# Fillers from a table, one guard per attention, and a new order of side steps in a four-layer attention kernel

### Which function is being tuned?

```python
# layer 0, attention (causal for the first, not for the second)
energy = jnp.einsum('bhsk,bhtk->bhst', Q, K)
lengths = jnp.sum(energy[:, :, 0, :] != 0, axis=-1)
energy = jnp.where(cols[None, None, None, :] >= lengths[:, :, None, None], -jnp.inf, energy)
if causal:
    energy = jnp.where(cols[None, :] > cols[:, None], -jnp.inf, energy)
score = jax.nn.softmax(energy / jnp.sqrt(jnp.asarray(dk, energy.dtype)), axis=-1)
out = jnp.einsum('bhst,bhtk->bhsk', score, V) * m
x1 = _layernorm(x + z, ln1_g, ln1_b)
...
# layer 1, attention (self: with a mask by target and a bias; cross: with a bias)
attn = jnp.einsum('bhqd,bhkd->bhqk', q, k) / TEMP
attn = attn + bias
if mask is not None:
    attn = jnp.where(mask[:, None, :, :], -jnp.inf, attn)
attn = jax.nn.softmax(attn, axis=-1)
out = jnp.einsum('bhqk,bhkd->bhqd', attn, v)
...
# layer 2, recurrence, behind its attention
def step(s, u_t):
    s = jax.nn.silu(s @ A.T) + u_t
    return (s, s)
...
# layer 3, attention
scores = scores * mask - (1.0 - mask) * NEG
attn = jax.nn.softmax(scores, axis=-1)
out = jnp.einsum('bhqk,bhkd->bhqd', attn, vh)
```

### Which lines change?

The number of fillers is no longer worked out from the model's waits: the strings FILLERS1 and FILLERS3 give it, one character per place (0 to 9, then a to z), ahead of each part and of each side step on TensorE, also between the two halves of a "turn", and once ahead of the recurrence. A filler has 384 columns instead of 512. Fillers may write more banks of PSUM; in the bank of the value products they add zeros. In "turn" the wait for the earlier copy of a half comes ahead of the wait for the exponents. The guard after each maximum goes; each job keeps its maxima (16 columns), and when the job's sums are inverted, one comparison and one product set the sums of fully masked rows to zero, and the spreading copy becomes a product with the same comparison. FILLS1, FILLS3 and KEPT1 are new, so side steps stand in other places, and 24 instead of 20 of the 36 second copies of phase 1 are VectorE's.

```diff
-FILLER = 512
-FILLED_SHARE = 0.8
-FILLED_SHARE3 = 0.9
-FILLER_TIME = 0.22
-MOST_FILLERS = 24
-FIRST_FILLERS = 6
-CHECK_FILLERS = 4
+FILLER = 384
+FIRST_FILLERS = 8
...
+TURNED_BANK2 = 6
+MIXED_BANK = 7
+COUNTS = "0123456789abcdefghijklmnopqrstuvwxyz"
...
-    def part(self, part, group):
+    def part(self, part, group, bank="now"):
-        bank = self.idle_bank()
+        if bank == "now":
+            bank = MIXED_BANK if part == "values" and group == 0 else self.idle_bank()
-        self.fillers(part, bank)
+        self.fillers(part, bank, m == a.groups - 1)
...
     def idle_bank(self):
         if not self.turned:
             return TURNED_BANK
-        last = self.last_in.get(LANES_BANK)
-        return LANES_BANK if last is None or last.k <= self.seen[last.lane] else None
-    def fillers(self, part, bank):
-        wait = 0.0 if bank is None or part == "none" else self.clock.waited * (FILLED_SHARE3 if self.jobs[0][0].layer == "l3" else FILLED_SHARE)
-        self.before[len(self.order) - 1] = bank, min(MOST_FILLERS, int(wait / FILLER_TIME))
-        self.clock.waited = 0.0
+        if self.mixed:
+            return MIXED_BANK
+        free = [LANES_BANK] + [b for parity in range(2) if all(g % 2 != parity for g in self.held) for b in scores_banks(parity)]
+        free = [b for b in free if self.last_in.get(b) is None or self.last_in[b].k <= self.seen[self.last_in[b].lane]]
+        return free[0] if free else None
+    def fillers(self, part, bank, last=False):
+        if part == "none":
+            return
+        at = len(self.order) - 1
+        self.before[at] = bank, COUNTS.index(next(self.filler_counts, "0")) * (bank is not None)
+        if part == "turn":
+            self.between[at] = TURNED_BANK2, COUNTS.index(next(self.filler_counts, "0"))
         if part in ("turn", "values"):
             self.turned = part == "turn"
+        if part == "values":
+            self.mixed = not last
...
 FILLS1 = (
-    "a1a 0ab . b . . a . a a . . . ab00bb . . . a b 00b0 . a 1 ba a . . . . . . ab . b . . b0 0 . 00 0 . "
-    "00 . 0 0 . 0 11 . 101 1 1 . 01 1a 11 . 01 . . . 1 . . . . a . . . . 01 . . . . . 1 . . . . . . 0 0 . "
-    "0 . 0 . 0 0 10101 11 1 111 1 . . . . 0 . ")
+    "a . a a ba a a . . . . . a 00b0 . . 0 . 0 ab b 0 a11a . ba . a b . a . . . . . . b0 0 b . . 0 0 00b "
+    "b . . 1 0 . 11 1 1 0 101 . 1 . 10 1 . . a . 1 . . . . . . 1 . 0 . . . 1 . . . . . . 0 b 0 . 0 . 0 . "
+    ". . 011 . 1111 . 1 . . . . 0 10 ")
 EARLY1 = "10111111001111111001110011111111111001001"
 FILLS3 = (
-    "01b . . . . . . . . . . b b . . . . . . . . . ")
+    "01 . . b . . . . . b b0 b b . . . . . . . . . ")
 EARLY3 = "11100111"
-KEPT1 = "ADAADDADDDAADDAAAADADDDDDDADDADAAADD"
+KEPT1 = "ADDAADDADDADDADADDAADDDDDDADDDDDAADD"
 KEPT3 = "DADDDDDD"
+FILLERS1 = (
+    "5040069011004100000050000000080000020200000100004000400102610270610000000000000000000000000002000120"
+    "00003002030810002001000500010000000008100000000000000000000000000000001000000000000000009000010205a2"
+    "0500a08170000000081a0000031220225")
+FILLERS3 = (
+    "00000400100610300000070000001c202081000000000800003c205")
 PLAN1 = Plan([(L0S, 0), (L0S, 1), (L0C, 0), (L0C, 1), (L1C, 0), (L1C, 1), (L1S, 0), (L1S, 1), (L2A, 0), (L2A, 1)],
-             FIRST1, [background(s) for s in range(TILES)], FILLS1, EARLY1, KEPT1)
-PLAN3 = Plan([(L3S, 0), (L3C, 0)], FIRST3, BEHIND3, FILLS3, EARLY3, KEPT3)
+             FIRST1, [background(s) for s in range(TILES)], FILLS1, EARLY1, KEPT1, FILLERS1)
+PLAN3 = Plan([(L3S, 0), (L3C, 0)], FIRST3, BEHIND3, FILLS3, EARLY3, KEPT3, FILLERS3)
 def build(nc, t):
@@ -592,8 +607,7 @@
...
+        def minus_max_of(a, s, m, places):
+            return minus_max[s][:, 0:a.heads].rearrange("p (q m) -> p q m", m=a.groups)[:, places, m]
...
+        warm_bank = {b: scores[:, b, P:P + FILLER] for b in range(LANES_BANK)} | {
+                     LANES_BANK: chain_ps[:, P:P + FILLER], TURNED_BANK: turned[:, 0, P:P + FILLER],
+                     TURNED_BANK2: turned[:, 1, P:P + FILLER], MIXED_BANK: mixed[:, P:P + FILLER]}
         def keep_warm(pe, bank, times):
-            out = chain_ps[:, :] if bank == LANES_BANK else turned[:, 0, :]
             for _ in range(times):
-                pe.matmul(out, filler[:, 0:P], filler[:, :], start=True, stop=True)
+                pe.matmul(warm_bank[bank], filler[:, 0:P], filler[:, :], start=bank != MIXED_BANK, stop=True,
+                          skip_group_check=True)
...
-            def core_turn(n, m):
+            def core_turn(n, m, at):
                 a, s = plan.jobs[n]
                 gi = plan.base[n] + m
                 for half in range(2):
+                    if gi >= 1:
+                        pe.wait_ge(sig[f"kept{half}"], gi)
+                    if half == 1 and ph != REDO:
+                        keep_warm(pe, *plan.between[at])
                     pe.wait_ge(sig["probs_ready"], 2 * gi + half + 1)
-                    if gi >= 1:
-                        pe.wait_ge(sig[f"kept{half}"], gi)
                     for q in range(2):
...
-                if ph != REDO:
+                if ph == 3 and at == first_values:
+                    pe.wait_ge(verdict, 1)
+                if ph != REDO and at in plan.before:
                     keep_warm(pe, *plan.before[at])
                 if kind == "scores":
                     core_scores(n, m)
                 elif kind == "turn":
-                    core_turn(n, m)
+                    core_turn(n, m, at)
                 elif kind == "values":
-                    if ph == 3 and at == first_values:
-                        pe.wait_ge(verdict, 1)
                     core_values(n, m)
...
+            keep_warm(pe, TURNED_BANK, PLAN1.at_end)
...
             keep_warm(pe, TURNED_BANK, FIRST_FILLERS)
+            pe.matmul(mixed[:, :], filler[:, 0:P], filler[:, 0:1].to_broadcast([P, 512]), start=True, stop=True)
...
-                out = minus_max_raw if a.guard else minus_max
...
-                        last = dve.tensor_reduce(out[:, par, half], src[:, half, :], axis=AX.X, op=ALU.max, negate=True)
-                    if a.guard:
-                        link(last)
-                        last = dve.scalar_tensor_tensor(minus_max[:, par, half], minus_max_raw[:, par, half],
-                                                        UNMASKED_MIN, minus_max_raw[:, par, half],
-                                                        op0=ALU.is_lt, op1=ALU.mult)
+                        last = dve.tensor_reduce(minus_max_of(a, s, m, half), src[:, half, :], axis=AX.X, op=ALU.max, negate=True)
...
-                    link(dve.reciprocal(sums[s][:, 0:a.heads], sums[s][:, 0:a.heads]))
-                    last = dve.tensor_copy(inverse[s][:, :].rearrange("p (h d) -> p h d", h=a.heads),
-                                           sums[s][:, 0:a.heads].unsqueeze(2).to_broadcast([P, a.heads, a.width]))
+                    total = sums[s][:, 0:a.heads]
+                    if a.guard:
+                        seen_any = minus_max[s][:, 0:a.heads]
+                        link(dve.tensor_scalar(seen_any, seen_any, UNMASKED_MIN, None, ALU.is_lt))
+                        link(dve.tensor_tensor(total, total, seen_any, ALU.mult))
+                    link(dve.reciprocal(total, total))
+                    spread = [P, a.heads, a.width]
+                    into = inverse[s][:, :].rearrange("p (h d) -> p h d", h=a.heads)
+                    if a.guard:
+                        last = dve.tensor_tensor(into, total.unsqueeze(2).to_broadcast(spread),
+                                                 seen_any.unsqueeze(2).to_broadcast(spread), ALU.mult)
+                    else:
+                        last = dve.tensor_copy(into, total.unsqueeze(2).to_broadcast(spread))
```

More of the change, by code:

```diff
@@ L266, in __init__ @@
         self.ready = {}
-        self.waited = 0.0
     def on_pe(self, start, time):
-        self.waited = max(0.0, start - self.pe)
         self.pe = max(self.pe, start) + time
@@ L286, in core @@
             self.on_pe(self.half_exp[gi] + SIGNAL, 0.43 * share)
-            waited = self.waited
             t = self.on_pe(self.exp[gi] + SIGNAL, 0.43 * share) + DRAIN
-            self.waited = waited
             self.act = max(self.act, t) + 0.5 * share
@@ L327, with __init__ @@
 class Plan:
-    def __init__(self, jobs, first, behind, fills, early, kept):
+    def __init__(self, jobs, first, behind, fills, early, kept, fillers):
         self.jobs = jobs
@@ L337, in __init__ @@
         self.kept_by_dve = [engine == "D" for engine in kept]
+        self.filler_counts = iter(fillers)
         self.lanes = [s for _, s in jobs]
@@ L344, in __init__ @@
         self.at = {}
-        self.before = {}
+        self.before, self.between = {}, {}
         self.turned = False
+        self.mixed = jobs[0][0].layer != "l3"
         self.seen = [0] * TILES
@@ L392, in __init__ @@
             self.pop(lane)
```

(22 more changed lines are left out.)

### What did one profiled run look like?

How to read it: one execution, slowest core, us unless ns; L and a number is a source line. 1 busy time by engine, 2 the same in 40 slices (tenths; PEclk the granted TensorE clock), 3 DMA queues, 4 the chain that set the end, 5 groups by cost and what they waited for, 6 DMA issues and landing times.

```text
span 268.9 us, 5581 instructions; the slowest of 8 cores (261.2 to 268.9 us)
## 1 busy us (share of the span) xinstructions
PE 223.8 (83%) x1983; PEld 144.9 (54%) x1983; DVE 149.1 (55%) x557; ACT 147.7 (55%) x528; POOL 20.5 (8%) x60
## 2 busy tenths in 40 slices
PE   7788697979887787799899888895979988897892
PEld 3454465546555464466566564462659645544541
DVE  1654574687585657545767847635530474447532
ACT  3067554057775686554787751466338756518630
POOL 7000011110011011000000123110200000010011
PEclk9999997999999999957999999998689997999999
DMA  5998899910000000000000000000000000000000
GB/s 122 291 277 215 258 347 334 314 56 2 0 5 0 0 2 2 0 0 4 1 2 0 2 1 1 2 1 0 2 0 2 0 1 2 1 2 0 2 0 18
DMA packets 3776, 15.30 MB, mean 57 GB/s; under 512 B 800, under 2 KB 2464, under 8 KB 2848
## 3 DMA queue, kind: packets, MB, share of 16 engines
q1 hardware_dynamic: 3744, 14.89, 17.9%
HBM read 14.82 MB, written 0.07 MB: 55 GB/s over the span
## 4 chain that ended last, share of the span: by engine, by line
PE 47%; ACT 22%; DVE 20%; issue 7%; POOL 1%; DMA 1%; SPq 0%; POOLq 0%; ACTq 0%; DVEq 0%
ACT probs L1092 16%; PE scores L816 9%; PE turned L832 9%; PE mixed L852 7%; PE chain_ps L871 5%; PE scores L871 4%; ACT probs_t L1105 4%; DVE minus_max_raw L1198 3%; PE turned L764 3%; DVE probs L1193 3%; PE scores L986 2%; PE turned L988 2%; DVE X L1254 1%; PE scores L810 1%; DVE stats L1227 1%
## 5 line engine op out<-in xcount | busy, mean ns | idle before, releaser
L1092 ACT ACTIVATE probs<-probs,minus_max 128x256 f32<-128x256 f32 x96 | 47.5, 496 | 27.2 <-DVE minus_max L1193 18.1
L832 PE MATMUL turned<-ident,probs 128*128 128x128 f32 x336 | 51.6, 296 | 9.4 <-ACT probs L1092 9.4
L832 PEld LDWEIGHTS turned<-ident,probs 128*128 128x128 f32 x336 | 39.6, 150 | 21.5 <-ACT probs L1092 15.2
L1092 ACT ACTIVATE probs<-scores,minus_max 128x256 f32<-128x256 f32 (+1 forms) x80 | 35.1, 458 | 26.6 <-DVE minus_max L1202 18.3
L764 PE MATMUL turned<-filler 128*128 128x512 bf16 x163 | 44.7, 393 | 1.3 <-POOL filler L730 1.3
L1105 ACT ACTIVATE probs_t<-turned 128x512 f32<-128x512 f32 (+1 forms) x61 | 33.1, 575 | 10.7 <-PE turned L832 10.7
L1193 DVE CUSTOM_DVE_ANT_0 probs<-scores,bias 128x256 f32<-128x256 f32 x64 | 23.7, 419 | 13.9 <-PE scores L816 13.9
L1214 DVE COPY probs_t<-turned 128x512 f32<-128x512 f32 (+1 forms) x27 | 18.3, 680 | 17.8 <-PE turned L832 17.7
L1198 DVE TENSOR_REDUCE minus_max_raw<-scores 128x2 f32<-128x512 f32 (+1 forms) x32 | 19.8, 620 | 12.3 <-PE scores L816 11.9
L764 PEld LDWEIGHTS turned<-filler 128*128 128x128 bf16 x163 | 15.5, 103 | 15.7 <-issue 4.7
L753 POOL TENSOR_TENSOR variance<-moments,eps 128x1 f32<-128x1 f32 x21 | 4.1, 194 | 243.0 <-DVE moments L1229 243.0
(11 more groups left out here) (224 smaller groups left out, 323.3 us busy)
## 6 DMA issues: line engine op xcount, KB each, us to landing
bias<-in_bias SPq DMA_DIRECT2D x4, 2048.0 KB, 33.1
w_l<-in_w_l SPq DMA_DIRECT2D x2, 1024.0 KB, 15.9
rows<-in_rows SPq DMA_DIRECT2D x1, 1728.0 KB, 16.2
rows<-in_rows SPq DMA_DIRECT2D x1, 448.0 KB, 7.0
w_l<-in_w_l SPq DMA_DIRECT2D x1, 384.0 KB, 13.7
w_l<-in_w_l SPq DMA_DIRECT2D x1, 320.0 KB, 5.7
w_l<-in_w_l SPq DMA_DIRECT2D x1, 192.0 KB, 3.0
w<-in_w SPq DMA_DIRECT2D x1, 192.0 KB, 18.4
```

Of the source, the lines that this page charges most:

```text
L832: last = pe.transpose(turned[:, half, q * S + c * P:q * S + (c + 1) * P], probs[gi % 2][:, 2 * half + q, c * P:(c + 1) * P], ident[:, :])
L1092: last = act.activation(probs[gi % 2][:, pos, 0:seen], src, ACT.Exp, bias=minus_max[:, gi % 2, pos:pos + 1], scale=-1.0 if a.added else 1. ...
```

### How fast was the old version?

| what | before |
|---|---|
| time, median of three runs | 273.8 us (272.16 to 275.2) |
| profiled execution | 270.7 us |
| its span on core 7 | 268.9 us |
| spans of the eight cores | 261.2 to 268.9 us |
| mean granted clock of the eight cores | 0.987 (core 2) to 0.947 (core 7) |
| busy on core 7: PE, DVE, ACT | 223.8 us, 149.1 us, 147.7 us |
| chain that ended last: PE, ACT, DVE, issue | 47%, 22%, 20%, 7% |
| fillers of 512 columns on core 7 | 181 |

### Faster or slower?

Change in run time: -6.4%.

The changed kernel takes 254.6 us (254.43 to 255.08), beside 273.3 us for the kernel before on the same chips: a ratio of 0.936 with a 95% interval of 0.931 to 0.940, so 18.7 us less by the medians and 17.6 us by the ratio. The forecast of 267.6 us had the side right and a third of the size; the time lies 8 us under its range.

The account below looks back on a forecast made before the run. The prediction took a chain going round PE, DVE and ACT as the bound, PE busy 83% of the span with 47% of the chain. Sum: 273.8 - 2.6 (guard) - 3.3 (clock) - 0.3 (order) = 267.6 us, range 262.5 to 272.5 us.

Parts of the forecast that it names:

- The guard: Guard operations between maximum and exponents: 3.8 us removed, at most 2.4 us added back, half on the path; net -2.6 us.
- The order: New side-step places and copies moved from ACT to DVE: about -0.3 us, both engines being at 55%.
- The clock: PE's lower clock level on core 7, about 28 us, costs about 6.6 us; more fillers win back half: -3.3 us.
- Fillers in the way: Fillers on the chain, five at the final step for 1.08 us today; more but shorter ones, placed by table: even.
- The rival: Up to ten fillers ahead of ready steps delay the chain at some twenty places by 0.3 us: 275 us; no separate chance.

### Why the size was wrong, term by term

The kernel is 18.7 us faster; the forecast said 6.2 us. Three parts of the change do it, in this order of size: the new places of side steps and copies (8 us), the fillers by table (6.5 us by the ratios, 7.6 us if the whole is taken as 18.7 us), and the guard (2 to 3.5 us). With the new order alone the kernel took 264.5 us beside 272.9 us; with order and guard the ratio was 0.959, which is 261.8 us; the table of fillers leads to a ratio of 0.936. The middle ratio rests on two runs and has an interval of 0.949 to 0.969, so the table's share can lie anywhere from 3.7 to 9 us.

**The guard: right.** It was costed at 2.6 us, from its 0.19 us at twenty places where the exponents waited, less what comes back. Putting it back into the changed kernel cost 2.3 us, and replacing it alone in the kernel before gave a ratio of 0.987, which is 3.5 us (interval 1.8 to 5.2), and 2.1 us at an equal clock.

**The order: the step that failed.** It was given 0.3 us, since VectorE and ScalarE were both busy for only 55% of the span; it brought 8 us. The 55% is an average over the kernel. The work goes round from engine to engine within each group, and an engine takes its instructions in order (in one trace VectorE left the inversion of sums that had been ready for 5 us behind a norm that waited for GpSimd), so it matters which side step stands ahead of the next maximum, inversion or copy. The first exponents of each job, on cores that had a clock of 0.985 to 0.997, show where the time went (us):

```
stretch                        before   new order   order and guard   changed kernel
second job to third            32.3     26.8        26.6              26.6
cross-attention, layer 0       33.5     34.3        33.3              33.3
cross-attention, layer 1       32.4     30.5        30.4              30.3
self-attention, layer 1        45.8     46.1        45.3              45.3
layer 2 and recurrence         43.8     43.7        43.9              41.9
layer 3, both attentions       32.6     31.7        31.7              31.6
```

The new order gets 5.5 us in the second job's stretch, 1.9 us in the cross-attention of layer 1 and 0.9 us in layer 3, and gives 0.8 us back in layer 0. Up to 1.7 us of the 5.5 are the clock (an estimate: half of 0.28 x 2 x 6 us), which had a mean of 0.72 from 44 to 50 us on core 2 of the kernel before and 1.00 on the core with the new order. Most of the rest comes from the side steps: with their new places alone, and the copies as before, the stretch took 28.1 us on a core at 0.972. Which single move does it stayed open. The fillers by table show on these cores in layer 2 alone, 43.9 to 41.9 us, where the clock had a mean of 0.83 from 165 to 185 us with order and guard and 1.00 after. Holding seven background steps back changed nothing (272.7 us), and swapping the base norm with a transpose it held up made the kernel no faster (274.4 us): in the trace VectorE then had it ahead of the inversion of the sums, which TensorE waited for. Places alone gave 3 us and the copies alone cost 8 us (279.9 us), while both together gave 8 us. The two strings are worth 8 us only as a pair; their effects do not add. Part of that is the clock, which was at 0.93 on all cores of the profiled execution with the copies alone. By lines fitted through span and clock of all cores, at an equal clock of 0.98, the copies cost 4.6 us on the old places (267.6 beside 263.0) and bring 2.9 us on the new ones (256.9 beside 259.8).

**The clock: right in kind, half in size, twice.** The mechanism was foreseen: more fillers, some between the halves of a transposition, keep TensorE at its upper level. The first error is the price of the lower level. It was put at 28 x 0.47 / 2 = 6.6 us, by TensorE's share of the whole chain. But where the clock is low, the chain is nearly all TensorE. Taken in slices of 1 us on core 7 of the kernel before, the low level holds for 28 us, and TensorE has 25 of them on the chain. Part of them lies between 116 and 125 us:

```profile
115.81 1.08 PE mixed L852 x16
116.89 1.90 PE turned L832 x8
118.79 0.43 PE chain_ps L871 x2
119.22 2.01 PE scores L816 x8
121.22 1.01 PE mixed L852 x16
122.24 1.90 PE turned L832 x8
```

From 115.81 to 125.86 us there is no other engine on the chain. Over the cores of 22 runs of the kernel before, 0.01 of clock cost 2.1 us, so the 0.053 that core 7 lacked cost 5.3 x 2.1 = 11 us, not 6.6; that is about 0.4 us for each of its 28 us at the lower level. The lines of the other kernels (1.3 to 1.8 us per 0.01) give about 0.25 to 0.35. The Trainium skill (TensorE: Matmul & The Clock Gate, section Terms) puts the penalty of the half clock at one half of the throttled time; the 0.4 measured here is somewhat less. The second error is that only half of the loss was taken as won back. The fillers by table won nearly all of it: in the profiled execution the clock is 0.994 to 0.998 on every core. The gain is that of the slowest core, which had 0.947 and 4.9 us more than the median core in the runs of the kernel before, and has 0.996 and 0.9 us more after. With guard and order but no table it had 0.956, and 4.0 x 1.8 = 7.2 us is what it lacked, beside 6.5 us by the ratios. In one execution with order and guard but no table a core at 0.985 took 251.2 us, as good as the changed kernel's, beside one at 0.927 with 262.8 us; in another it was 252.1 us at 0.984 beside 260.4 us at 0.946. The time is the slowest one's. The table's counts, its places and the width of 384 columns were not tried apart from each other.

**Fillers in the way: near even, as forecast.** The cores of the kernel with order and guard have 253.0 us at a clock of 0.98 and 1.8 us per 0.01, so 253.0 - 1.6 x 1.8 = 250.1 us at 0.996; the changed kernel's cores have 250.6 us on the mean. So at an equal clock its 306 fillers cost about 0.5 us more than the 166 wider ones of the old rule, within the scatter of the cores. Fillers do lie on the chain: 8.5 us of it on core 7 of the kernel before, 13.3 us with order and guard and the old rule, 9.8 us in the changed kernel. With every count of the table at zero the kernel took 299.3 us: the fillers carry 45 us of this kernel, of which the old rule already had all but about 7.

The rival, that up to ten fillers in a row ahead of ready steps would delay the chain to 275 us, did not come about, though the table has up to twelve in a row.

### What carries over to other kernels?

Price a low TensorE clock by the chain inside the low stretches, or by the cores of one run against each other (span over granted clock), not by TensorE's share of the whole chain; and where the slowest of eight cores is the metric, count what brings the worst core to the others. An order of small steps on in-order engines is not priced by busy shares: the same step moved by one place takes a wait away here and puts it there, and of two tables searched together one may be harmful alone. After every change of order look at the granted clock of each core first, since a shorter path and a lower clock can cancel.

### What was not expected of the hardware?

The clock fell without any long wait of TensorE: in the kernel without the table the longest was 2.2 us, with a granted clock of 0.73 to 0.80; in the kernel before the longest on core 7 was 1.8 us, at 0.947. Idle stretches of TensorE over 0.3 us numbered 52, 44 and, in the changed kernel at 0.994, 19. Cores with the same instructions got clocks from 0.927 to 0.985 in one execution, and 262.8 and 251.2 us with them; in another 260.4 us at 0.946 and 252.1 us at 0.984. On the mean of the cores the cost stays near a straight line: 1.8 us per 0.01 of clock, read with order and guard from cores between 0.943 and 0.985, gives 253.0 + 22 x 1.8 = 293 us at 0.76, and without the table the cores had 289.6 us at 0.76 on the mean. Core by core it does not hold there: one execution without the table had 286.4 us at 0.752 and 290.7 us at 0.787.
